# Two state-space scans on one core: 512-column steps become 1024-column steps over pairs of batches

## The chip, the cores and the metric

The kernel runs on one core of a Trainium2 chip. The metric is device time in microseconds (us). Its engines work from queues of their own and wait for each other by semaphores: TensorE (PE; PEld is its weight load) multiplies and transposes into PSUM, VectorE (DVE), ScalarE (ACT) and GpSimd (POOL) do elementwise work, SyncE (SP) issues the transfers.

## The reference

The input is 4 batches of 512 tokens with 256 channels. Four sublayers follow, each as x = x + LN(f(LN(x))):

1. a selective scan: dt = softplus(...), and for each of 16 states n, h[t] = exp(dt[t] A[n]) h[t-1] + dt[t] B[t,n] x[t], then y[t] = sum over n of C[t,n] h[t], plus D x
2. a feed-forward layer with signs of weights and inputs
3. a second selective scan of the same form, with other weights
4. a mixture of 16 experts, two per token, and a shared expert

The layer norm takes each token's mean and variance over the 256 channels. Since a layer norm's output has mean zero, the mean of the residual stays that of the input; the kernel keeps it in mean_in and takes it off before the last sublayer's router, and adds it again near the end.

## The kernel before

A block of channels is 128 partitions, so 256 channels are two halves (H = 2), and a half of a batch is a tile of 128 x 512. Stages before a scan (norm, transposition, projections, softplus, u = dt * x, transposition back to tokens) run over the four batches in turn, each batch one stage behind the one before it; in_turn writes that order out, and every engine goes through the same list of stages. The functions stage of each engine (L421, L779, L978, L1030) hold what that engine does in each.

A scan then has 64 steps (STEPS), batch by batch and 16 states per batch, and each step two units, one per half. For a unit:

- ScalarE writes the decay, an exponential of 128 x 512 (L878), into a ring of four tiles. For each step it also scales by B, per token: an identity of 128 x 128 for three of the batch's four chunks of 128 tokens, and the fourth chunk's 128 x 256 inputs themselves (L868). DIAGONAL = 3 is that number. These input parts run two steps ahead of the decays (AHEAD), in a ring of four.
- TensorE makes the scan's input in a PSUM bank: for three chunks a product with the scaled identity (L1153, an fp32 product is two instructions), for the fourth a transposition (L1155). There are four such banks.
- VectorE scans 512 columns (L574) from the decay and the PSUM bank into a ring of eight states.
- GpSimd multiplies the state by C, a row replicated over the partitions that SyncE loads per step (L976, L307).
- TensorE transposes the product and sums it in PSUM over the states (L1176), six units behind its input work (SUM_LAG). At each batch's first state it adds the skip term D x (L1172).

VectorE copies a finished batch's sum out of PSUM during the next batch (y_out, L554) and takes its statistics (y_stat_part, L540), for all batches but the last. That one's statistics are taken after the scan (L482), and ScalarE's normalisation reads it from PSUM (last_y).

The scan of each engine stands behind all its stages before it. It starts when all four batches' inputs are there: ScalarE waits for all step sizes and copies (L881 to L886), VectorE makes the diagonal of D first (L566), TensorE waits for all copies (L1183). The function centre (L397) takes mean_in off the residual, 16 operations on VectorE before the first scan. After a scan the list first_y holds the order of the statistics (y_stat) and normalisations (y_add).

Of the kernel before, what the change touches and what calls it, by code (L numbers as in the profile page):

```python
# [4 lines left out]
F32 = mybir.dt.float32  # L5
# [22 lines left out]
UNITS = N * H  # L28
STEPS = BATCH * N
STATE_RING, ABAR_RING, CREP_RING, V_RING, B_RING = 8, 4, 4, 4, 4  # L30
# [3 lines left out]
SUM_LAG = 6  # L34
DIAGONAL = 3
# [7 lines left out]
def sandwich_kernel(nc, x, eye, a_log, d_skip, w_in, w_dt, b_dt, gamma, beta, weight, bias, alpha,  # L43
# [3 lines left out]
    with ctx:  # L47
# [13 lines left out]
        state = arena[:, 2 * H * T:2 * H * T + STATE_RING * SEQ].rearrange("p (r t) -> p r t", r=STATE_RING)  # L61
# [4 lines left out]
        ring_end = 2 * CREP_RING * SEQ  # L66
# [4 lines left out]
        abar = rings[:, CREP_RING * SEQ:(CREP_RING + ABAR_RING) * SEQ].rearrange("p (r t) -> p r t", r=ABAR_RING)  # L71
# [86 lines left out]
        silu = sb("silu", [P, 2, INTER])  # L158
        gated = sb("gated", [P, 2, 2 * INTER])
        gatedT = sb("gatedT", [P, 2, 4, P])  # L160
# [8 lines left out]
        bank = [ctx.enter_context(nc.psum_tensor(f"bank{i}", [P, 512], F32)) for i in range(8)]  # L169
# [28 lines left out]
        dt_ready, u_ready, u0_ready = sem("dt_ready"), sem("u_ready"), sem("u0_ready")  # L198
# [36 lines left out]
        first_y = [("y_stat", 0), ("y_stat", 1), ("y_stat", 2), ("y_add", 0), ("y_add", 1), ("y_stat", 3), ("y_add", 2)]  # L235
# [14 lines left out]
        def last_y(c):  # L250

            return ysum_of[(Q - 1) % 2][c % CQ // 2][:, c % 2 * D:(c % 2 + 1) * D]
# [8 lines left out]
        def _(sp):  # L261
# [38 lines left out]
            def load_c(l, s):  # L300

                b, n = s // N, s % N
                if n == 0:
                    sp.wait_ge(c_stored[b], 16 * (l + 1))
                if s >= CREP_RING or l:
                    sp.wait_ge(hc_ready, l * BATCH * UNITS + H * (s + 1 - CREP_RING))
                sp.dma_start(crep[:, s % CREP_RING, :], c_rows[l][n, b * SEQ:(b + 1) * SEQ].partition_broadcast(P))\  # L307
                  .then_inc(crep_loaded[s % CREP_RING], 16)
# [17 lines left out]
            sp.wait_ge(state_free, 2 * BATCH * UNITS)  # L326
# [25 lines left out]
        def _(dve):  # L352
# [28 lines left out]
            def scale(name, q):  # L381
# [5 lines left out]
                if name != "x_norm":  # L387
# [8 lines left out]

            def centre(q):  # L397

                for c in range(q * CQ, (q + 1) * CQ):
                    done(dve.tensor_scalar(X[:, c, :], X[:, c, :], mean_in[:, c:c + 1], None, ALU.subtract))  # L400
# [20 lines left out]
            def stage(name, q, l):  # L421
# [27 lines left out]
                elif name == "err":  # L449

                    if k == 0:
                        ffn_weights()
                    elif k < Q - 1:
                        centre(k - 1)
# [12 lines left out]
                elif name == "dt":  # L467
                    settle()
# [6 lines left out]
                elif name == "u_turn":  # L475
                    if k == Q - 1:
                        for b in range(2, Q):
                            centre(b)
                elif name == "y_stat":
                    if q == Q - 1:  # L480
                        dve.wait_ge(state_free, l * BATCH * UNITS)
                        stat(tok_a, q, y_sum=True)  # L482
                elif name == "y_add":
                    scale(name, q)
# [39 lines left out]
            def ssm_weights(l):  # L524
# [3 lines left out]
                dve.tensor_scalar(a_sb[l][:, :, :], a_sb[l][:, :, :], -1.0, None, ALU.mult).then_inc(a_ready, 1)  # L528
# [7 lines left out]
            def y_stat_part(l, b, j):  # L536

                if j < CQ:
                    dve.wait_ge(ysum_free, l * H * (Q - 1) + H * b + j // 2 + 1)
# [9 lines left out]
            def y_out(l, b):  # L549

                dve.wait_ge(state_free, l * BATCH * UNITS + (b + 1) * UNITS)
# [5 lines left out]
            def scan(l):  # L557

                settle()
                base = l * BATCH * UNITS  # L560
                for q in range(Q):
                    dve.wait_ge(c_stored[q], 16 * (l + 1))
                dve.wait_ge(utr_copied, (l + 1) * Q * 2)
                dve.wait_ge(btok_copied, l + 1)
                for h in range(H):
                    dve.tensor_scalar(d_diag[:, h, :], ident[:, :], dskip_sb[l][:, h:h + 1], None, ALU.mult).then_inc(d_ready, 1)  # L566
                for s in range(STEPS):
                    for h in range(H):
                        u = s * H + h
                        dve.wait_ge(b_ready, base + u + 1)  # L570
                        dve.wait_ge(abar_ready, base + u + 1)
                        if u >= STATE_RING:
                            dve.wait_ge(state_free, base + u + 1 - STATE_RING)
                        dve.tensor_tensor_scan(state[:, u % STATE_RING, :], abar[:, u % ABAR_RING, :], bank[u % B_RING][:, :],  # L574
                                               0.0, ALU.mult, ALU.add).then_inc(h_ready, 1)
                    if s >= N and s % N == 2:
                        y_out(l, s // N - 1)
                    elif s >= N and s % N in (4, 6, 8, 10, 12):
                        y_stat_part(l, s // N - 1, (s % N - 4) // 2)
# [173 lines left out]
        def _(act):  # L753
# [10 lines left out]
            def normalise(name, q, l):  # L764
# [4 lines left out]
                for c in range(q * CQ, (q + 1) * CQ):  # L769
                    y = last_y(c) if name == "y_add" and q == Q - 1 else mix(c) if name == "m_norm" else src[:, c, :]  # L770
# [8 lines left out]
            def stage(name, q, l):  # L779
# [21 lines left out]
                elif name == "b_cols":  # L801
                    if l == 0 and q == 0:
                        for i in range(2):
                            act.wait_ge(ld_ssm[i], 32)
                            act.activation(a_sb[i][:, :, :], a_sb[i][:, :, :], ACT.Exp).then_inc(a_exp_ready, 1)
                elif name == "pre":
# [15 lines left out]
                elif name == "dt":  # L822
                    if l == 0 and q == 2:
                        act.wait_ge(fsign_in, 2)
# [614 lines left out]
```

## Time and profile before

| what | value |
|---|---|
| timed, median of 3 runs | 724.18 us (722.69 to 725.13) |
| span of the profiled execution, first to last instruction | 713.3 us |
| time outside that span, against the median | 10.9 us |
| TensorE busy | 640.6 us, 90% |
| VectorE busy | 542.7 us, 76% |
| ScalarE busy | 526.5 us, 74% |
| GpSimd busy | 443.4 us, 62% |
| mean granted TensorE clock | 0.949 |

The profiled execution's own time is known by its span alone; the median's other 10.9 us lie before the first and after the last instruction. The first scan runs from 57.6 to 218.6 us of the span, the second from 309.2 to 471.0. Busy shares are means over stages; what a wait costs is read from the instructions' order in time. A granted clock of 1.00 is 2.4 GHz, 0.50 is 1.2 GHz.

### The profile page before, as it was taken

The numbers are of one execution on the slowest core, as the hardware profiler recorded it, in microseconds if no ns is written. First come the engines' busy times: TensorE is split into PE (matmuls) and PEld (weight loads), VectorE is DVE, ScalarE is ACT, GpSimd is POOL, SyncE is SP. The second block draws the span as 40 slices with busy tenths as digits, with TensorE's granted clock in tenths as the row PEclk, the third lists the DMA queues.
The fourth block names the chain that finished last, engine by engine and source line by source line (L and its number), as shares of the span: only waits on it lengthen the run. The fifth ranks groups of instructions, "written<-read, shape, count | busy, mean of one in ns | idle before, by whom it ended". The sixth has DMA issues, their size and how long they took to land.

```text
span 713.3 us, 13062 instructions
## 1 busy us (share of the span) xinstructions
PE 640.6 (90%) x4408; PEld 550.0 (77%) x4409; DVE 542.7 (76%) x1030; ACT 526.5 (74%) x1295; POOL 443.4 (62%) x396
## 2 busy tenths in 40 slices
PE   4758999999994759489999999989999999999995
PEld 2348999999994423389999999988677777777684
DVE  6897999999998795969999999996932644434316
ACT  2959999999996969699999999975543562222224
POOL 0036999999998250359999999991575134333400
PEclk9959999999997869679999999999999999999998
DMA  6032555544450000134535454544123233333173
GB/s 185 7 72 80 147 143 141 145 141 143 141 149 1 0 0 6 26 98 147 159 130 155 135 149 142 147 141 151 59 97 110 74 104 105 108 105 106 55 244 118
DMA packets 57579, 77.86 MB, mean 109 GB/s; under 512 B 8112, under 2 KB 38480, under 8 KB 57520
## 3 DMA queue, kind: packets, MB, share of 16 engines
q1 hardware_dynamic: 53728, 66.75, 32.0%
q0 software_dynamic: 3792, 10.36, 4.1%
q8 instruction: 33, 0.54, 0.3%
q14 instruction: 26, 0.21, 0.1%
HBM read 58.21 MB, written 18.87 MB: 108 GB/s over the span
## 4 chain that ended last, share of the span: by engine, by line
PE 77%; DVE 10%; ACT 10%; issue 1%; POOL 1%; DMA 1%; ACTq 0%; DVEq 0%
PE bank L1153 25%; PE bank L1176 15%; PE bank L1221 12%; PE bank L1155 4%; ACT tok_a L771 3%; PE bank L1229 3%; PE bank L1230 3%; PE bank L1172 2%; PE bank L1066 2%; DVE st L373 2%; DVE arena L471 1%; PE bank L1323 1%; PE bank L1297 1%; PE bank L1289 1%; PE bank L1092 1%
## 5 line engine op out<-in xcount | busy, mean ns | idle before, releaser
L976 POOL TENSOR_TENSOR arena<-arena,rings 128x512 f32<-128x512 f32 x256 | 317.6, 1284 | 21.6 <-DVE arena L574 20.5
L574 DVE TENSOR_TENSOR_SCAN arena<-rings,bank 128x512 f32<-128x512 f32 x256 | 300.1, 1208 | 15.1 <-PE bank L1155 7.5
L1153 PE MATMUL bank<-rings,tok_a 128*128 128x128 f32 x1536 | 216.9, 278 | 4.7 <-ACT rings L868 4.7
L1153 PEld LDWEIGHTS bank<-rings,tok_a 128*128 128x128 f32 x1536 | 195.4, 195 | 5.3 <-issue 5.3
L878 ACT ACTIVATE rings<-arena,a_sb 128x512 f32<-128x512 f32 x256 | 170.1, 715 | 0.4 <-DVE arena L574 0.4
L1176 PE MATMUL bank<-ident,arena 128*128 128x128 f32 x1024 | 152.4, 273 | 1.1 <-POOL arena L976 1.1
L868 ACT ACTIVATE rings<-ident,b_tok 128x128 f32<-128x128 f32 x384 | 125.3, 393 | 0.4 <-ACT tok_a L833 0.4
L1176 PEld LDWEIGHTS bank<-ident,arena 128*128 128x128 f32 x1024 | 119.4, 141 | 1.9 <-POOL arena L976 1.8
L1016 POOL DMA_INDIRECT y_tok<-rings,dest x47 | 44.9, 955 | 85.1 <-DVE rings L715 84.8
L1155 PE MATMUL bank<-ident,rings 128*128 128x128 f32 x256 | 70.7, 276 | 0.0
L950 ACT ACTIVATE silu<-bank 128x176 f32<-128x176 f32 x47 | 14.9, 317 | 73.4 <-PE bank L1221 73.4
L715 DVE COPY rings<-bank 128x256 f32<-128x256 f32 x47 | 19.9, 424 | 63.4 <-PE bank L1230 63.4
L868 ACT ACTIVATE rings<-tok_a,b_tok 128x256 f32<-128x256 f32 x128 | 64.0, 500 | 0.0
L1221 PE MATMUL bank<-w_sb,rings 128*128 x188 | 63.4, 460 | 0.0
L991 POOL TENSOR_TENSOR arena<-arena,feat_a 128x512 f32<-128x512 f32 x8 | 13.2, 1645 | 72.8 <-DVE arena L471 72.8
L1010 POOL DMA_INDIRECT x_sorted<-tok_a,slot_u x32 | 33.1, 1035 | 29.4 <-DVE slot_u L652 19.9
L1221 PE MATMUL bank<-w_sb,feat_a 128*128 128x352 f32 x128 | 40.8, 461 | 1.6 <-DVE gated L619 1.6
L1221 PEld LDWEIGHTS bank<-w_sb,rings 128*128 128x128 f32 x188 | 32.1, 190 | 10.0
L1155 PEld LDWEIGHTS bank<-ident,rings 128*128 128x128 f32 x256 | 37.0, 145 | 0.0
L921 ACT ACTIVATE silu<-bank,x_scale 128x176 f32<-128x176 f32 x32 | 13.0, 407 | 31.5 <-PE bank L1221 28.5
L1221 PEld LDWEIGHTS bank<-w_sb,feat_a 128*128 128x128 f32 x128 | 24.0, 190 | 13.5 <-DVE gated L619 2.2
L619 DVE SCALAR_TENSOR_TENSOR gated<-bank,x_scale,silu 128x176 f32<-128x176 f32 x32 | 12.4, 398 | 27.1 <-ACT silu L921 26.9
(179 smaller groups left out, 942.0 us busy)
## 6 DMA issues: line engine op xcount, KB each, us to landing
rings<-c_rows SPq DMA_DIRECT2D x128, 256.0 KB, 3.4
w_sb<-w SPq DMA_DIRECT2D x18, 352.0 KB, 4.3
x_sorted<-zeros SPq DMA_DIRECT2D x47, 128.0 KB, 3.4
rings<-x_sorted SPq DMA_DIRECT2D x47, 128.0 KB, 2.0
arena<-w SPq DMA_DIRECT2D x2, 2048.0 KB, 12.7
residual<-x SPq DMA_DIRECT2D x4, 512.0 KB, 5.8
tok_a<-y_tok SPq DMA_DIRECT2D x4, 512.0 KB, 7.5
w_sb<-y_tok SPq DMA_DIRECT2D x4, 512.0 KB, 8.4
```

The costliest lines, as they stand in the source:

```text
L574: dve.tensor_tensor_scan(state[:, u % STATE_RING, :], abar[:, u % ABAR_RING, :], bank[u % B_RING][:, :], 0.0, ALU.mult, ALU.add).then_inc( ...
L771: act.activation(dst[:, c, :], y, ACT.Identity, scale=rstd[:, c:c + 1], bias=shift[:, c:c + 1])\
L868: ins = act.activation(dst, src, ACT.Copy, scale=b_tok[:, c, n:n + 1])
L878: act.activation(abar[:, u % ABAR_RING, :], dtT[:, h, b * SEQ:(b + 1) * SEQ], ACT.Exp, scale=a_sb[l][:, h, n:n + 1]).then_inc(abar_ready, 1)
L976: pool.tensor_tensor(s, s, crep[:, k % CREP_RING, :], ALU.mult).then_inc(hc_ready, 1)
L1010: pool.indirect_dma_start(out=x_sorted, out_offset=bass.IndirectOffsetOnAxis(ap=slot_u[k][:, c:c + 1], axis=0), in_=tok_a[:, c, :], in_off ...
L1016: pool.indirect_dma_start(out=y_tok, out_offset=bass.IndirectOffsetOnAxis(ap=dest[:, i:i + 1], axis=0), in_=tile_y[:, i % LOADS, :], in_of ...
L1153: pe.matmul(o, tok_a[:, c, h * P:(h + 1) * P], v_ring[:, s % V_RING, j, 0:P], start=True, stop=True)
L1155: ins = pe.transpose(o, v_ring[:, s % V_RING, j, h * P:(h + 1) * P], ident[:, :])
L1176: ins = pe.matmul(y_part(b, j, h), state[:, u % STATE_RING, j * P:(j + 1) * P], ident[:, :], start=False, stop=n == N - 1, is_transpose=Tr ...
L1221: ins = pe.matmul(bank[k][:, 0:2 * INTER], xT[h], w13_sb[:, h, e, :], start=h == 0, stop=h == H - 1)
L1229: pe.matmul(ysum[o][:, 0:D], gatedT[:, k, 0, :], w2a[:, e, :], start=first, stop=False)
```

## The change

- Steps and pairs: steps no longer go batch by batch, but through the 16 states of a pair of batches, the batches in turn (batch_state). A step is one scan over both halves, 1024 columns from two joined PSUM banks (both). So that the second half starts from zero, the first column of its step size is set to 1e30 (LONG_STEP) after u is made, and its decay becomes zero; A is kept below -1e-25 (LEAST_RATE). The last step of a layer is scanned and multiplied in two halves.
- ScalarE's exponential (decays) covers one half of both batches of the pair, 1024 columns, and is issued for two steps at a time into one of two buffers of 4 x 512; the second lies in the memory of silu, gated and gatedT, joined as late. The order in its queue is: decays of a pair of steps, then the input parts of those two steps.
- GpSimd multiplies 1024 columns by the C row, read twice over (to_broadcast).
- The rings count steps now: STATE_RING, ABAR_RING, CREP_RING and V_RING 4, B_RING 2, SUM_LAG 3. The number of products per half and step is 2, and 3 in every third step (diagonals), in place of always 3.
- The scan begins on the first two batches: ScalarE issues the first decays and input parts within batch 1's stage u_turn, TensorE does batch 3's u_turn after its inputs of step 1, and VectorE makes the diagonal of D in batch 3's stage dt.
- Batches 0 and 1 are copied out and get their statistics during the second pair; batches 2 and 3 get theirs after the scan and are normalised from PSUM.
- centre is gone. In the second layer's y_add, mean_in is subtracted from the norm's shift (less_mean), one more small VectorE operation per batch.
- The sign of the feed-forward weights is taken in b_cols rather than in dt, their transposition follows in batch 0's dt, and gatedT is cleared after the second scan.

```diff
-STATE_RING, ABAR_RING, CREP_RING, V_RING, B_RING = 8, 4, 4, 4, 4
+STATE_RING, ABAR_RING, CREP_RING, V_RING, B_RING = 4, 4, 4, 4, 2
+PAIR = 2 * N
+LEAST_RATE, LONG_STEP = 1e-25, 1e30
-SUM_LAG = 6
-DIAGONAL = 3
+SUM_LAG = 3
...
+        abar_pair = [x.rearrange("p (r h t) -> p r h t", r=2, h=H) for x in
+                     (rings[:, CREP_RING * SEQ:ring_end], late[:, 0:2 * H * SEQ])]
...
-        first_y = [("y_stat", 0), ("y_stat", 1), ("y_stat", 2), ("y_add", 0), ("y_add", 1), ("y_stat", 3), ("y_add", 2)]
+        first_y = [("y_stat", 0), ("y_stat", 1), ("y_add", 0), ("y_add", 1), ("y_stat", 2), ("y_stat", 3), ("y_add", 2)]
...
+                if less_mean:
+                    done(dve.scalar_tensor_tensor(shift[:, g], mom[:, g, 0], -1.0, rstd[:, g], ALU.mult, ALU.mult))
+                    settle()
+                    dve.tensor_tensor(shift[:, g], shift[:, g], mean_in[:, g], ALU.subtract).then_inc(scale_ready, 1)
...
 # VectorE, scan(l)
+                for s in range(STEPS):
+                    dve.wait_ge(b_ready, base + s + 1)
+                    dve.wait_ge(abar_ready, H * ((base + s) // 2 + 1))
+                    if s >= STATE_RING:
+                        dve.wait_ge(state_free, base + s + 1 - STATE_RING)
+                    h_s, decay_s = state[:, s % STATE_RING, :], abar_pair[s // 2 % 2][:, s % 2]
+                    if s < STEPS - 1:
+                        dve.tensor_tensor_scan(h_s, decay_s.rearrange("p h t -> p (h t)"), both[s % B_RING][:, :],
                                                0.0, ALU.mult, ALU.add).then_inc(h_ready, 1)
...
+                    if s in (PAIR + 1, PAIR + 2):
+                        y_out(l, s - PAIR - 1)
+                    elif PAIR + 4 <= s < PAIR + 4 + 2 * (2 * CQ + 2) and s % 2 == 0:
+                        y_stat_part(l, *divmod((s - PAIR - 4) // 2, CQ + 1))
...
 # ScalarE, stage("u_turn", q, l)
+                    if q == 1:
+                        decays(l, 0)
                     for j in range(2):
                         act.wait_ge(utr_ready, k * 2 + j + 1)
                         act.activation(tok_a[:, q * CQ + 2 * j:q * CQ + 2 * j + 2, :],
                                        bank[4 + j][:, :].rearrange("p (c d) -> p c d", c=2), ACT.Copy).then_inc(utr_copied, 1)
+                    if q == 1:
...
+                        for s in range(AHEAD):
+                            input_part(l, s)
...
+            def decays(l, s):
+                b, n = batch_state(s)
+                if n == 0:
...
+                if s >= ABAR_RING:
+                    act.wait_ge(h_ready, l * STEPS + s + 2 - ABAR_RING)
+                for h in range(H):
+                    act.activation(abar_pair[s // 2 % 2][:, :, h, :],
+                                   dtT[:, h, b * SEQ:(b + 2) * SEQ].rearrange("p (r t) -> p r t", r=2), ACT.Exp,
+                                   scale=a_sb[l][:, h, n:n + 1]).then_inc(abar_ready, 1)
...
             def scan(l):
+                act.wait_ge(utr_copied, (l + 1) * Q * 2)
+                for s in range(AHEAD, STEPS, 2):
+                    decays(l, s)
+                    input_part(l, s)
+                    input_part(l, s + 1)
...
 # GpSimd, stage("dt", q, l) and product(l)
+                    pool.wait_ge(u_ready, k + 1)
+                    pool.memset(dtT[:, H - 1, q * SEQ:q * SEQ + 1], LONG_STEP).then_inc(edge_ready, 1)
...
+                    h_both = state[:, s % STATE_RING, :].rearrange("p (h t) -> p h t", h=H)
+                    c_row = crep[:, s % CREP_RING, :].unsqueeze(1).to_broadcast([P, H, SEQ])
+                    pool.tensor_tensor(h_both, h_both, c_row, ALU.mult).then_inc(hc_ready, 1)
...
 # TensorE, scan(l)
+                def inputs(s):
+                    pe.wait_ge(v_ready, base + s + 1)
+                    if s >= B_RING:
+                        pe.wait_ge(h_ready, base + s + 1 - B_RING)
...
+                pe.wait_ge(utr_copied, l * Q * 2 + 4)
+                for s in range(STEPS):
+                    inputs(s)
+                    if s == 1:
+                        stage("u_turn", Q - 1, l)
+                    if s >= SUM_LAG:
+                        total(s - SUM_LAG)
...
+def batch_state(s):
+    return s // PAIR * 2 + s % 2, s % PAIR // 2
+def diagonals(s):
+    return 3 if s % 3 == 2 else 2
```

## Rows read from the trace of the kernel before

**Rows 1.** The page, busy us (share of the span) and instructions.

```profile
PE 640.6 (90%) x4408; PEld 550.0 (77%) x4409; DVE 542.7 (76%) x1030; ACT 526.5 (74%) x1295; POOL 443.4 (62%) x396
```

**Rows 2.** Busy by window, first scan's middle: PE, PEld, DVE, ACT, POOL, clock, DMA share.

```profile
64.00:214.00 150.00, 150.00 (x1359) 150.00 (x1358) 145.25 (x150) 150.00 (x359) 147.32 (x119) 1.00 0.50 144
```

**Rows 3.** The chain that ended last, skip products of two batches: start, us.

```profile
103.72 0.89 PE bank L1172 x8
...
144.42 0.89 PE bank L1172 x8
```

**Rows 4.** Timeline, ScalarE in mid-scan: start, us from first start to last end.

```profile
119.33 1.32 ACT L878 ACTIVATE rings<-arena,a_sb 128x512 f32<-128x512 f32 x2
...
120.56 0.97 ACT L868 ACTIVATE rings<-ident,b_tok 128x128 f32<-128x128 f32 x3
...
121.43 0.49 ACT L868 ACTIVATE rings<-tok_a,b_tok 128x256 f32<-128x256 f32 x1
...
121.83 1.32 ACT L878 ACTIVATE rings<-arena,a_sb 128x512 f32<-128x512 f32 x2
```

**Rows 5.** Groups by shape: count, busy us and mean ns, idle before them.

```profile
L574 DVE TENSOR_TENSOR_SCAN arena<-rings,bank 128x512 f32<-128x512 f32 x256 | 300.1, 1208 | 15.1 <-PE bank L1155 7.5 <-issue 3.8 <-ACT rings L878 3.6
...
L878 ACT ACTIVATE rings<-arena,a_sb 128x512 f32<-128x512 f32 x256 | 170.1, 715 | 0.4 <-DVE arena L574 0.4
...
L540 DVE BATCH_NORM_STATS2 st<-tok_a 128x6 f32<-128x256 f32 x24 | 9.6, 401 | 0.0
...
L554 DVE COPY tok_a<-bank 128x512 f32<-128x512 f32 x12 | 7.6, 672 | 0.0
```

**Rows 6.** One line's instructions, a scan of 256 columns: ns min/median/max.

```profile
L626 DVE TENSOR_TENSOR_SCAN arena<-counts_sb,bank x1: 685/685/685, 498.8 to 498.8; 128x256 f32<-128x256 f32 x1
```

**Rows 7.** Timeline, starts of the first scan (44 to 63) and of the second.

```profile
44.10 1.64 POOL L991 TENSOR_TENSOR arena<-arena,feat_a 128x512 f32<-128x512 f32 x1 [4.60 <-DVE arena L471]
...
52.71 1.27 ACT L833 ACTIVATE tok_a<-bank 128x512 f32<-128x512 f32 x2 [0.94 <-PE bank L1104]
...
56.65 1.49 PE L1153 MATMUL bank<-rings,tok_a 128*128 128x128 f32 x6
...
57.55 2.33 DVE L574 TENSOR_TENSOR_SCAN arena<-rings,bank 128x512 f32<-128x512 f32 x2 [2.85 <-ACT rings L878]
...
58.14 1.49 PE L1153 MATMUL bank<-rings,tok_a 128*128 128x128 f32 x6
...
62.55 2.33 DVE L574 TENSOR_TENSOR_SCAN arena<-rings,bank 128x512 f32<-128x512 f32 x2 [0.17 <-ACT rings L878]
...
295.58 1.64 POOL L991 TENSOR_TENSOR arena<-arena,feat_a 128x512 f32<-128x512 f32 x1 [4.43 <-DVE arena L471]
...
308.78 0.42 PE L1155 MATMUL bank<-ident,rings 128*128 128x128 f32 x1
...
309.24 1.22 DVE L574 TENSOR_TENSOR_SCAN arena<-rings,bank 128x512 f32<-128x512 f32 x1 [2.88 <-PE bank L1155]
...
312.23 4.55 DVE L574 TENSOR_TENSOR_SCAN arena<-rings,bank 128x512 f32<-128x512 f32 x4 [0.27 <-ACT rings L878]
```

**Rows 8.** Timeline, GpSimd's last products of the first scan.

```profile
205.74 14.84 POOL L976 TENSOR_TENSOR arena<-arena,rings 128x512 f32<-128x512 f32 x12
```

**Rows 9.** The chain of waits at the end of the first scan: start, us.

```profile
217.33 1.22 DVE arena L574
...
218.65 1.96 DVE shift L388
...
220.63 4.04 ACT tok_a L771 x8
```

**Rows 10.** Timeline, statistics of the last batch.

```profile
221.33 1.42 DVE L373 BATCH_NORM_STATS2 st<-bank 128x6 f32<-128x256 f32 x4 [0.45 <-PE bank L1176]
```

**Rows 11.** Busy by window before the first scan's first sums, columns as in rows 2.

```profile
58.00:60.00 2.00, 2.00 (x12) 2.00 (x11) 1.88 (x2) 2.00 (x7) 1.08 (x1) 0.53 0.00 0
```

More of the change, by code:

```diff
@@ L166, in sandwich_kernel @@
         w_buf = early[:, 2 * C * D:3 * C * D].rearrange("p (h t) -> p h t", h=H)
-        bank = [ctx.enter_context(nc.psum_tensor(f"bank{i}", [P, 512], F32)) for i in range(8)]
+        both = [ctx.enter_context(nc.psum_tensor(f"both{i}", [P, H * SEQ], F32)) for i in range(B_RING)]
+        bank = [both[i // H][:, i % H * SEQ:(i % H + 1) * SEQ] for i in range(H * B_RING)]
+        bank += [ctx.enter_context(nc.psum_tensor(f"bank{i}", [P, 512], F32)) for i in range(H * B_RING, 8)]
         ysum = bank[4:6]
@@ L379, in stat, with scale @@
                 stat_of[q] = norms[0]
-            def scale(name, q):
+            def scale(name, q, less_mean=False):
                 g = slice(q * CQ, (q + 1) * CQ)
@@ L769, in normalise @@
                 for c in range(q * CQ, (q + 1) * CQ):
-                    y = last_y(c) if name == "y_add" and q == Q - 1 else mix(c) if name == "m_norm" else src[:, c, :]
+                    y = last_y(c) if name == "y_add" and q >= 2 else mix(c) if name == "m_norm" else src[:, c, :]
                     act.activation(dst[:, c, :], y, ACT.Identity, scale=rstd[:, c:c + 1], bias=shift[:, c:c + 1])\
@@ new lines, in input_part @@
+            def input_part(l, s):
+                b, n = batch_state(s)
+                if s >= V_RING:
+                    act.wait_ge(b_ready, l * STEPS + s + 1 - V_RING)
+                for j in range(CQ):
+                    c = b * CQ + j
+                    dst, src = ((v_ring[:, s % V_RING, j, 0:P], ident[:, :]) if j < diagonals(s) else
+                                (v_ring[:, s % V_RING, j, :], tok_a[:, c, :]))
+                    ins = act.activation(dst, src, ACT.Copy, scale=b_tok[:, c, n:n + 1])
+                ins.then_inc(v_ready, 1)
@@ L1001, in _ @@
                 stage(name, q, 2)
+            pool.wait_ge(h_ready, 2 * STEPS)
+            pool.memset(gatedT[:, :, :, :], 0.0).then_inc(gT_cleared, 1)
             pool.wait_ge(sorted_zeroed, 16 * TILES)
@@ L1023, in _ @@
                           ("gate", 2): 4, ("gate", 3): 10}
+            y_two_read = [False]
             def stay_busy(n, spare):
@@ L1082, in stage @@
                         b_columns(l)
-                elif name == "dt" and l == 0 and q == Q - 1:
+                elif name == "dt" and l == 0 and q == 0:
                     weight_turns()
@@ L1138, in scan @@
             def scan(l):
-                base = l * BATCH * UNITS
-                def inputs(u):
-                    s, h = u // H, u % H
-                    if h == 0:
-                        pe.wait_ge(v_ready, l * STEPS + s + 1)
-                    if u >= B_RING:
-                        pe.wait_ge(h_ready, base + u + 1 - B_RING)
-                    for j in range(CQ):
-                        o = bank[u % B_RING][:, j * P:(j + 1) * P]
-                        if j < DIAGONAL:
-                            c = s // N * CQ + j
-                            pe.matmul(o, tok_a[:, c, h * P:(h + 1) * P], v_ring[:, s % V_RING, j, 0:P], start=True, stop=True)
-                        else:
-                            ins = pe.transpose(o, v_ring[:, s % V_RING, j, h * P:(h + 1) * P], ident[:, :])
+                base = l * STEPS
+                def inputs(s):
+                    pe.wait_ge(v_ready, base + s + 1)
+                    if s >= B_RING:
+                        pe.wait_ge(h_ready, base + s + 1 - B_RING)
+                    for h in range(H):
+                        for j in range(CQ):
+                            o = both[s % B_RING][:, h * SEQ + j * P:h * SEQ + (j + 1) * P]
+                            if j < diagonals(s):
+                                c = batch_state(s)[0] * CQ + j
+                                pe.matmul(o, tok_a[:, c, h * P:(h + 1) * P], v_ring[:, s % V_RING, j, 0:P], start=True, stop=True)
+                            else:
+                                ins = pe.transpose(o, v_ring[:, s % V_RING, j, h * P:(h + 1) * P], ident[:, :])
                     ins.then_inc(b_ready, 1)
```

192 lines of the change are left out of this document (79 added, 113 removed).

## The prediction

> **What bounds it now.** I read the page's busy times first, then the busy time by window, the chain of waits, the groups by shape, and last the instructions in order of time in the two scans. The busy shares of the whole span mix stages and settle nothing [rows 1]. In the first scan's middle TensorE and ScalarE are busy all of 150 us, GpSimd 147.3 and VectorE 145.3, at full granted clock [rows 2]: four engines within 3%, so relieving one is worth little. The chain of waits names TensorE: the skip products of two successive batches start 40.70 us apart [rows 3], 2.544 us per step (one batch, one of the 16 states, both 128-channel halves). TensorE issues 11 instructions per half (6 for three fp32 products, 1 transpose, 4 summing transposes), 22 a step, and 16 skip instructions a batch: 16 x 22 + 16 = 368. 150 us for 1359 is 0.1104 each [rows 2], so 40.6: TensorE alone explains the pace. The other stages keep their order, so the sum is made in the two scans, their starts and their ends.
>
> **Costs of one new step.** TensorE: two or three products per half in turn, 20.67 instructions x 0.1106 (40.70/368) = 2.29, and 0.11 for skip products = 2.40. ScalarE: an exponential is issued every 1.23/2 = 0.615, a 128-column scaling every 0.87/3 = 0.29, a 256-column one in 0.40 [rows 4]; that is 0.84 ns per column between sizes, so 1024 columns are 0.615 + 512 x 0.00084 = 1.045 (bounds: no gain, 1.23; all of the fixed part gone, 0.86; nearest row: the slope). With 2.33 scalings of 128 and 1.67 of 256 a step takes 1.045 + 1.34 = 2.39, against 2.50. VectorE: scans of 256 and 512 columns take 685 and 1208 ns [rows 5, 6], 2.04 ns per column, so 1024 last 2.26 and issue every 2.16 (512: two in 2.33, so one each 1.11 [rows 7]; bounds 2.09 and 2.22). GpSimd: twelve products in 14.84 are 1.233 apart [rows 8]; 1024 columns lie between 2.19 and 2.47, I take 2.33. By busy time the step would fall from 2.544 to 2.40.
>
> **The wait that takes its place.** ScalarE now takes a pair's two exponentials ahead of the same pair's scalings, and those exponentials overwrite the buffer of two pairs before. They wait for the scan three steps back. The ring for inputs still has four places, but the scalings stand behind that wait in the queue and can't use them; TensorE's products, and the scan, stand behind the scalings. One lap, from the end of scan s-3 to the end of scan s+1:
> two exponentials 2.09; scalings of step s 1.38 and the last one's drain 0.10; TensorE's 12 instructions with their last matmul's end 1.60; scan s until the next is issued 2.16; scan s+1 2.26; hand-overs, 0.04 each [rows 7] (transposition ended 309.20, scan began 309.24) 0.12. Sum 9.71 for four steps, 2.43. Steps with three products lengthen the lap by 0.11 when they are first of a pair (2 more instructions, 0.11 less on ScalarE) and by up to 0.27 when second: 0.13 on average, so 9.83, or 2.457 a step. This is above every engine's busy time, so the lap decides. Its bounds: the exponentials' move it by -0.37 to +0.37, the scans' by -0.14 to +0.12, which is 5.8 and 2.2 or less a layer; GpSimd at its upper bound would set 2.47 itself, +0.8 a layer.
> Work inside laps that used to hide behind TensorE: per layer four blocks of 16 skip instructions, 7.1 [rows 3] (8 in 0.89), and on VectorE two copies-out (four of 0.6) and their statistics (eight of 0.33 and two aggregates), about 5.7 [rows 5] (issued a little closer than they last). A lap leaves TensorE some 0.7 idle and VectorE 1.2, so part is absorbed. Bounds 0 and 12.8; I take 5.8. From the third step to the end of the last scan: 62 x 2.457 + 5.8 = 158.1. Before: 218.55 - 62.55 = 156.0 [rows 7, 9]. Plus 2.0 a layer, **+4.0**.
> The state ring, the sum's lag of three steps and the C rows keep their distance in steps. The DMA engines are half busy [rows 2] with the same bytes; I cost that at nothing. SyncE still waits for batch 3's step size before the second layer's second C row, which is needed only a scan and a product later: nothing. The clearing of GpSimd's gated buffer moves from the program's first instruction to behind the second scan's sums, where GpSimd waits for row numbers anyway: nothing, or about 1 if that cover is gone. Of the small memsets of each batch's first column the one of batch 1 is on the path below.
>
> **The start.** The scan may begin after two batches, but DVE's queue still has batch 3's step size ahead of it, and TensorE's has two steps' inputs ahead of batch 3's transposes. First layer: GpSimd's product for batch 1 ends 45.74 [rows 7], the memset (not shown; 0.1 to 1.0, I take 0.3) 46.05; two exponentials 48.1; two copies 49.3 (a pair takes 1.27); scalings of steps 0 and 1 end 50.7 and 52.1; copies of batch 2 53.3. TensorE is at the half clock there, 0.53 granted [rows 11], 7 instructions in 1.49 [rows 7] (56.65 to 58.14): 12 take 2.6, so inputs end 53.4 and 56.0. The first scan so starts at 53.5, 4 us sooner than 57.55. But batch 3's transposes end at 57.3, ScalarE has stood idle for their copies, 58.6; exponentials 60.7; scalings 62.1; TensorE, which has waited 4.8 us, does 12 at the low clock, 64.9. Then the third step starts; before it did at 62.55. **+2.4**; at full clock +1.2. The second layer's chain is the same, 251.5 later (295.58 for 44.10): 316.4 for 312.23 + 2.22 = 314.45, **+1.9**. The early scans buy nothing: two steps are done and the third is late.
> Taking the mean off is free either way: sixteen VectorE operations go, but before the first scan VectorE ended by waiting for ScalarE's copies. The moved sign activation (under 1) delays an exponential that VectorE isn't yet free for.
>
> **The end.** Before, the last scan ends at 218.55, and VectorE's next small operation is held 1.96 us, until GpSimd's products are through; ScalarE's eight normalisations start at 220.63, 2.08 after [rows 9]. After, GpSimd begins the last-but-one product when its scan ends, 2.2 before the last, ends it 0.2 after that, and does two halves: 2.7 after. +0.6. Now batches 2 and 3 both get their statistics there, 1.42 [rows 10] and an aggregate each, done 6.4 after the scan; the eight normalisations end at 6.8, so only the root and scale of batch 2's come late, +0.5. In the second layer each scale has one more operation and its wait, +0.5 once. Both layers: **+2.7**.
> On the held operation the Trainium skill, SBUF — State Buffer, Who interferes with whom, says that a VectorE instruction with two SBUF inputs and a GpSimd one that reads SBUF exclude each other for the whole instruction. The trace agrees (1.96 us against some 0.16 elsewhere). By it the scans, with one input in PSUM, stay free of GpSimd, and the sum is unchanged.
>
> **Sum.** 4.0 + 4.3 + 2.7 = +11.0 on a span of 713.3; the other 10.9 of the 724.18 median lie outside the profile and stay. **735**, and a measurement can tell about 0.3%, 2.2 us.
>
> **Rivals.**
> A, faster (chance 0.16): the lap has slack that I don't see and the busiest engine sets 2.40 a step, extras included: 62 x 2.40 = 148.8, minus 7.2 a layer, with starts and ends +7.0: 717. For it: four engines each lose fixed parts. Against: the lap's terms are all measured intervals. It decides if the lap is under 9.6.
> B, no change (0.14): the skip products and copies-out fit into the laps' idle time and TensorE is back at its full clock for the third step: 735 - 11.6 - 2.4 = 721, or 727 with half of the first.
> C, slower (0.08): the 1024 column exponential saves nothing, 1.23: the lap gets 0.37 longer, 62 x 0.0925 x 2 = 11.5: 746.
> D, much slower (0.03): GpSimd reads the repeated C row at the pace of its slower products (1.64 for 512 columns [rows 7]): 3.1 a step, 62 x 0.65 x 2 = +80: 815.
> E (0.03): TensorE has short idle times in each lap, where before it had none in 150 us, and its clock falls from 2.4 to 1.2 GHz for a tenth of the scans: 0.24 a step, +30: 765. The skill's TensorE: Matmul & The Clock Gate, A second HAM failure mode, reports clocks that oscillate with such short waits between groups; no row here shows such short waits at either clock, [rows 2] has none at all.
> The forecast has 0.56.
>
> **Numbers.** Range 721 to 746: B's lower edge to C. It leaves out A, D and E. Faster by over 0.3%: A and a third of B, 0.21; within 0.3%: the rest of B, 0.09; slower 0.70.
>
> **What would show it.** Right: exponentials of 1024 columns near 1.15 long; ScalarE idle before them, released by the scan; TensorE idle before each pair's first products, released by the scalings; a step of 2.45 to 2.48 between the ends of the scan; the third scan starting near 65; two bn statistics after the last scan. Wrong: TensorE without idle time in mid-scan and skip products under 77 us apart for two batches (A), or GpSimd busy throughout (D).

## The result and the profile after

The changed kernel takes 736.36 us (median of 4 runs, 732.26 to 738.51), the kernel before 724.65 in the runs beside it: a ratio of 1.0158, 95% interval 1.0117 to 1.0200. That is slower by 1.6%, as forecast (735). Where some runs of an experiment below fell in a slower state of the chip (one of e3_both's four, two of f3_both_centre_restored's six), the time given is the median of the others, as in the ratios.

The page of the kernel after, busy times as in [rows 1]:

```profile
PE 641.3 (87%) x4234; PEld 534.6 (73%) x4237; DVE 527.8 (72%) x888; ACT 515.9 (70%) x1167; POOL 428.7 (58%) x278
```

Every engine but TensorE has less to do than before (ScalarE 11 us, GpSimd 15), and the kernel is slower. The same window as in [rows 2]:

```profile
64.00:214.00 150.00, 145.24 (x1253) 139.42 (x1252) 135.26 (x78) 139.56 (x289) 133.87 (x57) 1.00 0.45 135
```

TensorE and ScalarE were busy for all 150 us; now every engine idles for 4.8 us or more. None of them is the bound. The chain of waits (start, us) names what is:

```profile
94.27 2.30 DVE arena L571
96.57 0.02 issue
96.59 2.19 ACT rings L874 x2
98.78 1.39 ACT rings L887 x4
100.17 0.04 issue
100.22 0.71 PE both L1170 x4
100.93 0.22 PE both L1172 x2
101.15 0.45 PE both L1170 x4
101.59 0.22 PE both L1172 x2
101.81 0.87 PE bank L1199 x8
102.69 0.67 PE both L1170 x6
103.35 0.11 PE both L1172
103.46 0.67 PE both L1170 x6
104.13 0.12 PE both L1172
104.26 0.02 issue
104.28 2.30 DVE arena L571
```

A scan's end frees a buffer of decays, ScalarE's two exponentials fill it, the four scalings of the next step follow, then TensorE's inputs for both steps with a sum between them, then the pair's second scan. Call this round a lap: it covers four steps and takes 10.01 us here. From 74.58 to 133.99 the chain has six such laps, 9.90 each or 2.475 a step.

The groups by shape in the stretch 90 to 190 of the kernel after (busy, mean ns | idle before them, and who ended it) answer to [rows 5]. Instructions are counted whole here, so GpSimd's 94.4 us is more than the 91.8 that lie within the window:

```profile
L986 POOL TENSOR_TENSOR arena<-arena,rings 128x1024 f32<-128x1024 f32 x40 | 94.4, 2371 | 8.2 <-DVE arena L571 7.0
...
L571 DVE TENSOR_TENSOR_SCAN arena<-rings,both 128x1024 f32<-128x1024 f32 x20 | 45.3, 2282 | 5.7 <-PE both L1172 5.5
...
L874 ACT ACTIVATE late<-arena,a_sb 128x1024 f32<-128x1024 f32 x20 | 21.9, 1144 | 2.2 <-DVE arena L571 1.8
```

The idle times follow the lap: ScalarE waits for the scan, the scan for TensorE, GpSimd for the scan. In the two whole scans TensorE's weight load waits 31.2 us for the scalings (L887), 4.5 of them in one wait.

**Where the time went.** The profiled execution of before, 713.3 us long, was about 10 us shorter than the timed ones beside the result, whose spans (1.8 less than their times, see below) are 721 to 726. A second profile of it (f4_kernel_before_again) has 726.2. Neither stands for the median, whose span is 722.9, so the sum is made against both, in us of their spans (differences of the times before rounding):

```
stretch                              before   before, 2nd   after    against 1st, 2nd
to the third step's scan              62.6       64.5        64.5      +2.0    0.0
from there to the end of scan 1      156.0      156.7       159.9      +3.9   +3.2
to the third step in layer 2          95.9       96.1        99.0      +3.0   +2.8
from there to the end of scan 2      156.5      156.7       160.2      +3.7   +3.5
the rest                             242.3      252.2       252.0      +9.7   -0.2
sum                                  713.3      726.2       735.6     +22.3   +9.3
```

### The profile page after: what moved, and what is told of

It is laid out like the page before. It is cut to its first block, busy times and chain, and to the rows that moved or that the text cites. A ratio compares the mean times of both kernels' runs of the same rounds, so it can differ in the third digit from the quotient of the medians.

```text
span 735.6 us, 12199 instructions
## 1 busy us (share of the span) xinstructions
PE 641.3 (87%) x4234; PEld 534.6 (73%) x4237; DVE 527.8 (72%) x888; ACT 515.9 (70%) x1167; POOL 428.7 (58%) x278
## 4 chain that ended last, share of the span: by engine, by line
PE 52%; ACT 23%; DVE 19%; issue 3%; POOL 1%; DMA 0%; ACTq 0%; DVEq 0%; POOLq 0%
PE both L1248 12%; PE both L1170 11%; DVE arena L571 9%; ACT rings L874 6%; ACT rings L887 6%; PE bank L1199 4%; PE both L1172 3%; ACT late L874 3%; PE bank L1256 3%; PE bank L1257 3%; DVE st L378 2%; PE both L1082 2%; PE bank L1191 2%; ACT tok_a L773 2%; PE bank L1350 1%
## 5 line engine op out<-in xcount | busy, mean ns | idle before, releaser
L986 POOL TENSOR_TENSOR arena<-arena,rings 128x1024 f32<-128x1024 f32 x126 | 297.0, 2370 | 46.7 <-DVE arena L571 42.3
L1170 PE MATMUL both<-rings,tok_a 128*128 128x128 f32 x1192 | 183.8, 286 | 19.0 <-ACT rings L887 17.0
L1170 PEld LDWEIGHTS both<-rings,tok_a 128*128 128x128 f32 x1192 | 158.3, 197 | 32.4 <-ACT rings L887 31.2
L571 DVE TENSOR_TENSOR_SCAN arena<-rings,both 128x1024 f32<-128x1024 f32 x64 | 144.8, 2282 | 28.8 <-PE both L1172 21.6
L571 DVE TENSOR_TENSOR_SCAN arena<-late,both 128x1024 f32<-128x1024 f32 x62 | 140.5, 2282 | 18.5 <-PE both L1172 16.7
L887 ACT ACTIVATE rings<-ident,b_tok 128x128 f32<-128x128 f32 x298 | 99.3, 387 | 0.4 <-ACT tok_a L835 0.4
L887 ACT ACTIVATE rings<-tok_a,b_tok 128x256 f32<-128x256 f32 x214 | 97.6, 494 | 0.0
L1172 PE MATMUL both<-ident,rings 128*128 128x128 f32 x428 | 90.7, 278 | 0.0
L874 ACT ACTIVATE rings<-arena,a_sb 128x1024 f32<-128x1024 f32 x64 | 70.1, 1142 | 19.4 <-DVE arena L571 12.3
L874 ACT ACTIVATE late<-arena,a_sb 128x1024 f32<-128x1024 f32 x64 | 70.2, 1145 | 7.9 <-DVE arena L571 6.5
L1248 PE MATMUL both<-w_sb,rings 128*128 x188 | 63.4, 460 | 0.0
L1172 PEld LDWEIGHTS both<-ident,rings 128*128 128x128 f32 x428 | 57.0, 146 | 0.0
```

The source lines that it names most:

```text
L571: dve.tensor_tensor_scan(h_s, decay_s.rearrange("p h t -> p (h t)"), both[s % B_RING][:, :], 0.0, ALU.mult, ALU.add).then_inc(h_ready, 1)
L874: act.activation(abar_pair[s // 2 % 2][:, :, h, :], dtT[:, h, b * SEQ:(b + 2) * SEQ].rearrange("p (r t) -> p r t", r=2), ACT.Exp, scale=a_ ...
L887: ins = act.activation(dst, src, ACT.Copy, scale=b_tok[:, c, n:n + 1])
L986: pool.tensor_tensor(h_both, h_both, c_row, ALU.mult).then_inc(hc_ready, 1)
L1170: pe.matmul(o, tok_a[:, c, h * P:(h + 1) * P], v_ring[:, s % V_RING, j, 0:P], start=True, stop=True)
L1172: ins = pe.transpose(o, v_ring[:, s % V_RING, j, h * P:(h + 1) * P], ident[:, :])
```

## The experiments

The theory after the result is the lap above (L): the order "exponentials, then the same pair's scalings" on ScalarE lets one wait hold both. Rivals: the coarse units set the pace, whatever ScalarE's order (two PSUM places of 1024 columns, and scans of 2.2 us in a row), with ScalarE outside the lap (G); or TensorE's own work, 2.40 a step with skip products, is nearly the bound (W).

**Scalings ahead of the wait** (e1_inputs_first). The scalings ("input parts") of steps 2 and 3 come before the loop, and in the loop each pair's exponentials are followed by the next pair's scalings:

```
 for s in range(AHEAD, STEPS, 2):
     decays(l, s)
-    input_part(l, s); input_part(l, s + 1)
+    for i in (s + 2, s + 3):
+        if i < STEPS: input_part(l, i)
```

> The changed kernel, but ScalarE's input parts run one pair of steps ahead again: parts 2 and 3 come before the loop, and in the loop each pair's exponentials are followed by the NEXT pair's input parts. Nothing is left out. Theory L (the lap exponentials, scalings, products, scan, scan, of 9.9 us for four steps, sets the pace): TensorE no longer waits for scalings behind a waiting exponential; a step falls from 2.47 to about 2.36 in the first half of a scan, each scan by some 10 us, the kernel from 736 to 716 (712 to 722). Rival G (the coarse units set it: two PSUM places of 1024 columns and scans of 2.2 us in a row, whatever ScalarE's order): the step stays at 2.47 and the time at 736. Rival W (TensorE's work, 2.40 a step with skip products, is nearly the bound, and the wait was hiding it): 2.44 a step, 732.

Measured 716.24 (713.52 to 721.18), ratio 0.9900 [0.9864, 0.9936]. Its windows in mid-scan, against the kernel after in its own:

```profile
100.00:180.00 80.00, 79.58 (x711) 78.48 (x710) 76.59 (x48) 80.00 (x169) 76.90 (x34) 1.00 0.50 149
```
```profile
90.00:190.00 100.00, 96.86 (x838) 92.72 (x837) 91.84 (x54) 94.68 (x196) 91.84 (x40) 1.00 0.47 142
```

ScalarE goes from 94.7% to 100% busy and the step from 2.475 to 2.373 (its exponentials of every other pair start at 98.82 and 108.31, four steps apart). The chain of waits runs through ScalarE's queue alone here:

```profile
101.02 2.66 ACT rings L887 x8
103.68 2.08 ACT rings L874 x2
105.76 2.66 ACT rings L887 x8
```

The instructions are the same, their order another: the lap was the bound, and in this stretch ScalarE's work is, with TensorE (79.58 of 80 us) close behind. Both scans together get 23.2 us shorter and the parts before each another 3.0, but in the profiled execution the rest behind the second scan is 5.6 longer. There a small VectorE operation is held for 2.8 us (last section), and TensorE then works for some 10 us with a granted clock of 0.65 to 0.67.

**The second pair early** (e2_early_second_pair). ScalarE makes the exponentials and scalings of steps 2 and 3 before the copies of batch 3, for which it stood idle, and the loop begins with the third pair:

```
 elif name == "u_turn":
+    if q == Q - 1:
+        decays(l, AHEAD)
+        for s in range(AHEAD, 2 * AHEAD): input_part(l, s)
```

> The changed kernel, but ScalarE issues the second pair of steps (exponentials and input parts of steps 2 and 3) before it waits for batch 3's copies. The loop's order is as in the change. Nothing is left out. Theory L, start part: the third step starts when TensorE is through with batch 3's transposes, about 4.5 us sooner than the 64.5 of the change in the first layer and the same in the second, and the steps stay at 2.47: 736 - 9 = 727 (725 to 730). Rival (what the start gains is lost again, since the lap then starts with the first scans and ScalarE is late anyway): 733 or more.

Measured 724.88 (723.80 to 725.98), ratio 1.0002 [0.9992, 1.0012]. The third step's scan starts here behind the second, on VectorE:

```profile
55.06 4.46 DVE L571 TENSOR_TENSOR_SCAN arena<-rings,both 128x1024 f32<-128x1024 f32 x2 [3.29 <-issue]
59.53 4.46 DVE L571 TENSOR_TENSOR_SCAN arena<-late,both 128x1024 f32<-128x1024 f32 x2
```

59.53 against 64.51: 5.0 us in the first layer. In the second the stretch from scan 1 to the third step takes 93.4 for 99.0, 5.5 less. The time falls by 11.5 in all against the kernel after, just more than the 6 to 11 expected.

**Both** (e3_both).

> Both edits at once: second pair before batch 3's copies, and input parts one pair ahead of the exponentials in the loop. Nothing is left out. Theory L: 2.30 a step in the first half, third step 4.5 us sooner, 14 us less per scan: 708 (704 to 714), below the kernel before. Rival G: as e2, 727. Rival W: TensorE's work of 2.40 a step is the floor, 62 x 2.40 is 149 us a scan from the third step: 713 to 718.

Measured 706.22, ratio 0.9740 [0.9721, 0.9760]. The gains nearly add up (30.1 for 20.1 and 11.5), and the span from the third step's scan to the last is 149.1 (58.63 to 207.75) for 159.9. From 100 to 180 ScalarE is busy for 80.00 us and TensorE for 79.87: the two are level. This version beats both kernels.

**Exponentials of 512 columns** (e4_exp_512). Each exponential of 1024 columns becomes two of 512, the rest stays.

> The changed kernel with each exponential of 1024 columns split into two of 512 (one per batch), in the same place of the queue and signalled once. Nothing is left out. Theory L: the lap gets longer by 4 x 0.615 - 2 x 1.045 = 0.37 us, so 0.093 a step and 5.8 us a scan: 748 (744 to 751). Rival G (ScalarE is not in the chain that sets the pace): ScalarE's work rises to 2.57 a step, above 2.47, so that it becomes the bound by busy time alone: 0.10 a step, 748 as well; but then e1 would not have moved. Rival W: as G.

Measured 748.37 (748.01 to 748.54), ratio 1.0328 [1.0310, 1.0345]. Four exponentials issue in 2.45 to 2.51 us, where two long ones take 2.09. By the lap that is some 0.4 x 15.5 laps x 2 layers = 12, and 12.0 came out, but this is no proof of the lap. From 77.17 to 134.02 the chain of waits lies in ScalarE's queue alone, 11 pairs of 5.17 us:

```profile
92.78 2.46 ACT late L875 x4
95.23 2.66 ACT rings L889 x8
97.89 2.45 ACT rings L875 x4
```

The longer lap would give 5.15 a pair, so both limits stand at one place and G's expectation was 748 as well. The run doesn't part L from G; e1 does. The saving of the long exponential is real, so the changed kernel doesn't pay rival C's price.

**The mean's subtraction restored** (f1_centre_restored). On the changed kernel, centre is put back, and the norm's shift loses its second operation:

```
+    elif k < Q - 1: centre(k - 1)        # in "err"; centre(2), centre(3) in "u_turn"
-    scale(name, q, l == 1)
+    scale(name, q)
```

> The changed kernel with one part undone: the input's mean is again taken off the residual by 16 VectorE operations ahead of the first scan, and the norm's shift has no third operand. The prediction charges the new form 0.5 us (two small dependent VectorE operations per norm in the middle). In the changed kernel's trace VectorE stands idle for 3.29 us before the first scan and for 5.06 us before the third, so the 3.2 us of the last eight subtractions are hidden there. Theory: 0.5 to 1 us faster than the changed kernel, 735.5. Rival (the subtractions were worth taking out, since they delay the products at the start): 738 to 739.

Measured 732.86 (731.83 to 734.59), ratio 1.0096 [1.0064, 1.0128], 3.1 below the next experiment, which ran beside it and takes the changed kernel's time to 0.4 us. That is more than either theory gave: the subtraction costs nothing where it was (the third step starts at 63.65, for 64.51), but its replacement costs 2.6. From the end of scan 1 to the third step of layer 2 the changed kernel takes 99.0, this one 96.4 (223.62 to 320.00), the kernel before 95.9 and 96.1. VectorE, then GpSimd of the kernel after, behind its first scan (start, us):

```profile
224.54 0.17 DVE L393 SCALAR_TENSOR_TENSOR shift<-mom,rstd 128x4 f32<-128x4 f32 x1
224.74 1.20 DVE L395 TENSOR_TENSOR shift<-shift,mean_in 128x4 f32<-128x4 f32 x1
225.86 0.17 DVE L390 RECIPROCAL rstd<-std 128x4 f32<-128x4 f32 x1
226.06 1.10 DVE L393 SCALAR_TENSOR_TENSOR shift<-mom,rstd 128x4 f32<-128x4 f32 x1
227.20 0.65 DVE L395 TENSOR_TENSOR shift<-shift,mean_in 128x4 f32<-128x4 f32 x1
...
231.97 0.65 DVE L395 TENSOR_TENSOR shift<-shift,mean_in 128x4 f32<-128x4 f32 x1
```
```profile
224.65 1.27 POOL L978 TENSOR_TENSOR arena<-arena,rings 128x512 f32<-128x512 f32 x1
225.88 1.27 POOL L981 TENSOR_TENSOR arena<-arena,rings 128x512 f32<-128x512 f32 x1
227.11 5.49 POOL L996 TENSOR_TENSOR residual<-residual,tok_a 128x256 f32<-128x256 f32 x8
```

Operations of 128 x 4 that last 0.16 elsewhere last here until an instruction of GpSimd is over: 224.74 + 1.20 = 225.94 for 224.65 + 1.27 = 225.92, and 226.06 + 1.10 = 227.16 for 225.88 + 1.27 = 227.15. Each small operation more in this chain meets one more instruction of GpSimd. With the second one gone (VectorE of this experiment):

```profile
223.73 0.17 DVE L397 SCALAR_TENSOR_TENSOR shift<-mom,rstd 128x4 f32<-128x4 f32 x1
...
224.02 1.11 DVE L397 SCALAR_TENSOR_TENSOR shift<-mom,rstd 128x4 f32<-128x4 f32 x1
...
227.09 1.43 DVE L378 BATCH_NORM_STATS2 st<-bank 128x6 f32<-128x256 f32 x4 [0.18 <-PE bank L1210]
```

one long operation (1.11) stands for three, and batch 3's statistics wait for TensorE's sum again.

**The first scans late** (f2_inputs_after_batch_3). The scalings of steps 0 and 1 and their products stand behind batch 3's copies and transpositions again:

```
-    if q == 1:          # ScalarE's scalings of steps 0 and 1
+    if q == Q - 1:
...
+    stage("u_turn", Q - 1, l)          # TensorE, ahead of the scan's loop
     for s in range(STEPS):
         inputs(s)
-        if s == 1: stage("u_turn", Q - 1, l)
```

> The changed kernel with one part undone: ScalarE's input parts of steps 0 and 1 and TensorE's first inputs stand again behind the copies and transposes of the last batch; the first pair's exponentials stay ahead. In the changed kernel's trace the last batch's transposes wait behind the first two steps' inputs on TensorE (they start at 56.27 and their copies at 56.90, where kernel before has its copies at 52.71, 53.7 with the start's own delay of 1.0). Theory: the copies come back to about 54.1 to 55.9, then parts 0 and 1 for 2.8, exponentials 2.2, parts 2 and 3 for 2.8, TensorE 0.9: the third step's scan starts at 64.6 against 64.51, so the early scan is worth nothing and the time is 735 to 737. Rival (the early start is worth what its first scan gains, 57.55 - 54.99 = 2.6 us in each layer): 741 to 742.

Measured 735.99 (733.41 to 738.58), ratio 1.0135 [1.0099, 1.0171]: no difference from the changed kernel. The first scan is 4.6 us later (59.58 for 54.99), and the third step's starts at 63.96 against 64.51. The early scan buys nothing: in the changed kernel batch 3's transpositions stand behind the first inputs and start at 56.27, here at 52.25.

**Both, with the mean's subtraction restored** (f3_both_centre_restored).

> The fastest kernel so far (706.32: the second pair's exponentials and input parts ahead of the last batch's copies, and the input parts one pair ahead of the exponentials in the loop) with the mean's subtraction put back on VectorE. Theory: 0.5 to 1 us less than without it, 705.5. Rival (here VectorE has less idle time at the start, and the subtractions of the last two batches push the first scans): 708 to 709.

Measured 704.58, ratio 0.9699 [0.9661, 0.9738]; the interval meets e3's. Whether it gains anything there stays open, as the two didn't run side by side. Their traces show next to none of the 2.6 us: from the end of scan 1 to the third step this one takes 94.2 and e3 94.4. One small operation is gone, but another is held longer, for 2.79 us where e3's took 1.20:

```profile
214.88 2.79 DVE L397 SCALAR_TENSOR_TENSOR shift<-mom,rstd 128x4 f32<-128x4 f32 x1
```

**The kernel before, profiled again** (f4_kernel_before_again).

> The kernel before, unchanged, for a second profile. Its profiled execution spans 713.3 us while its timed ones span 722 to 724. If the stop of all engines that the changed kernel's trace shows in the shared expert's stage (ScalarE waits of 3.8 and 2.4 us that no semaphore of the core ends, about 10 us in all) belongs to neither kernel, this trace shows it too, with a span of 722 to 724. If it comes with the change, the span is 713 again and those waits are absent.

Measured 728.06 (one run), span 726.2. ScalarE's waits that no event of the core ends, in this profile (us in total, times, longest):

```profile
ACT gatedT L926 <- remote: 3.8, 1, 3.8
ACT silu L921 <- remote: 2.4, 1, 2.4
```

They stand at the same instructions in the kernel after (L930 and L925, 3.8 and 2.4) and not in the first profile of before. In that stretch of the shared expert, from 530 to 600, the first profile of before, this one and the kernel after in turn:

```profile
530.00:600.00 70.00, 69.17 (x350) 51.84 (x348) 29.05 (x88) 34.29 (x120) 27.62 (x29) 1.00 0.30 99
```
```profile
530.00:600.00 70.00, 64.05 (x299) 46.30 (x299) 24.07 (x74) 30.16 (x102) 25.09 (x27) 0.93 0.25 83
```
```profile
530.00:600.00 70.00, 64.12 (x297) 46.44 (x296) 24.99 (x73) 29.67 (x96) 28.39 (x30) 0.93 0.25 83
```

The stop occurs with both kernels: eleven of the twelve traces here have such waits in that stage, and only the first of before has none. It accounts for the 9.7 of "the rest" against the first profile, and is no part of the change's cost.

**Three scaled identities in every step**, on the changed kernel (g1_changed_3_diagonals) and on the fastest (g2_best_3_diagonals): `diagonals(s)` returns 3, where it had 2, 2, 3 in turn.

> The changed kernel with three of the four chunks as scaled identities in every step (before: two, two, three in turn), so ScalarE writes 3 x 128x128 and 1 x 128x256 for every step. Theory: every pair's lap runs scan 2.30, two exponentials 2.19, four copies 1.39 (1.29 where three are identities, by the chain), TensorE's inputs, so only the first step's copies of a pair lie on it: 0.10 us less in two thirds of 31 laps and two layers, about 4 us: 732 against 736.4. Rival (ScalarE is bound by its whole work, as its 93% busy share would suggest): 0.107 us in two thirds of 124 steps, 9 us: 727. Rival (ScalarE's copies are hidden): 736.

> The fastest kernel so far (both reorderings, the mean's subtraction back on VectorE, 706.29) with three scaled identities in every step. In its kind of loop ScalarE is busy 100% and GpSimd 97%, with products of 2.37 to 2.40. Theory: ScalarE's 0.107 us in two thirds of the steps is taken off, but GpSimd's product is the next limit 0.03 us behind: 0 to 3 us less, 704. Rival (ScalarE alone binds and GpSimd's 2.38 is stretched by others): 697 to 699. Rival (TensorE or GpSimd binds already): 706.

Measured 742.89, ratio 1.0237 [1.0213, 1.0262], and 716.77, ratio 0.9880 [0.9857, 0.9903]: 6.5 us slower than the changed kernel and 12.2 slower than the fastest, where I expected a gain. (They ran at another time; by the ratios it is 6 and 13.) Both expectations counted only ScalarE's 0.107, though the fastest kernel's own window, 64 to 200, had TensorE busy for 135.80 of 136 us. Mid-scan in the second of them, then TensorE's inputs of one half with three identities (start, us to last end) and, from the kernel after, of one with two:

```profile
64.00:200.00 136.00, 136.00 (x1233) 136.00 (x1231) 126.29 (x74) 128.88 (x273) 125.97 (x54) 1.00 0.47 142
```
```profile
121.00 0.83 PE L1187 MATMUL both<-rings,tok_a 128*128 128x128 f32 x6
121.67 0.27 PE L1189 MATMUL both<-ident,rings 128*128 128x128 f32 x1
121.78 0.83 PE L1187 MATMUL both<-rings,tok_a 128*128 128x128 f32 x6
```
```profile
97.71 0.61 PE L1170 MATMUL both<-rings,tok_a 128*128 128x128 f32 x4
98.16 0.38 PE L1172 MATMUL both<-ident,rings 128*128 128x128 f32 x2
98.38 0.61 PE L1170 MATMUL both<-rings,tok_a 128*128 128x128 f32 x4
```

A half takes 0.78 against 0.67, since a product is two instructions and a transposition one. The third identity saves 0.107 on ScalarE and costs 0.22 on TensorE. In the fastest kernel TensorE is then the bound: 22 instructions a step and the skip products are 2.54, and from 58.76 to 216.21 the 62 steps take 2.54 each, 157.5 where f3 took 149.1. (Between the scans this execution takes 2.5 less than f3's, and the operation that f3 held for 2.79 lasts 0.53 there. Behind them it takes 3.8 less, which stays unexplained.) In the changed kernel TensorE's part of the lap grows: its laps are 10.14 (94.48 to 104.62), and the scan 162.7 for 159.9. This was read off the traces after the fact; no further run tested it.

## Why the prediction was right, step by step

- **The lap sets the pace**: right, shown by e1. Terms against the trace: two exponentials 2.09 predicted, 2.19 on the chain with the last one's drain; scalings and drain 1.48 (1.39); TensorE's first step 1.60 (1.60); the scan 2.26 (2.28 long). A lap of 9.83 was 9.90. One part of the way is another than forecast: I had the lap pass through scan s (2.16 until the next is issued), but in the chain it passes beside it, through TensorE's eight summing transpositions and its inputs of step s+1, 2.22 us, or 2.45 when that step has three products. The two ways are nearly of one length, so the sum held.
- **Work inside the laps**, taken as 5.8 a layer between 0 and 12.8: 159.9 less 62 x 2.475 leaves 6.4. Steps: +4.0 predicted for both layers (158.1 less 156.0 is 2.1, rounded down to 2.0); +6.8 against the second profile, +7.6 against the first. This is the largest error of a term: 1.1 us a layer from the lap and 0.6 from the work inside it.
- **The start**, +2.4: the third step's scan starts 19.4 after batch 1's product on GpSimd; before, 18.4 and 19.0 in its two profiles. The change's part is 0.4 to 1.0. In place and order it is as forecast, but the price was too high: batch 3's transpositions were priced at the lower clock, and took 1.04 us for eight at a granted clock of 1.00 (56 to 58). The chain from batch 1's product was forecast 1.4 longer than it was. The memset, for which no row stood, took 0.10 and ended 0.16 behind the product, for the 0.3 assumed. f2 bears out the claim "the early scans buy nothing". VectorE and TensorE of the kernel after at the start:

```profile
54.99 4.46 DVE L571 TENSOR_TENSOR_SCAN arena<-rings,both 128x1024 f32<-128x1024 f32 x2 [3.29 <-issue]
64.51 4.46 DVE L571 TENSOR_TENSOR_SCAN arena<-late,both 128x1024 f32<-128x1024 f32 x2 [5.06 <-PE both L1172]
```
```profile
61.54 1.23 PE L1170 MATMUL both<-rings,tok_a 128*128 128x128 f32 x6 [4.24 <-ACT rings L887]
```

- **The clock**: behind those 4.24 idle us the third step's inputs run at the lower of the two levels again (granted 0.51 from 62 to 64; 14 instructions from 61.54 to 64.47 on the chain, 0.21 each against 0.11). In mid-scan the granted clock stays 1.00 with the short waits of every lap, each under a microsecond. Rival E fell.
- **Between the scans**, +1.9 for the start of layer 2 and +1.6 for the end of layer 1: 3.5 forecast, 2.8 to 3.0 measured. The sum is near, its parts were not: f1 shows 2.6 of it to be the second small operation, which I priced at 0.5 and besides placed "in the second layer". It acts in the middle, after the first scan (the section on the change places it wrongly too). Without it only 0.2 to 0.4 would be left for the later start and the second batch's statistics.
- **The end of layer 2**: the other 1.1 didn't appear. The rest after the second scan is 252.0 against 252.2.
- **"Taking the mean off is free either way"**: wrong. VectorE's side was costed, not where its replacement stands.
- **The other 10.9 us "lie outside the profile"**: wrong. The run's own time outside the span is 1.8 (737.38 less 735.6); the profiled execution was a short one. The total came out because both kernels have the same stop, and 10.9 was added as a whole.
- **The total** is right in part by luck: the scans were forecast 2.8 to 3.6 too low, and the start and the end of layer 2 too high, by 0.4 to 2.4 and by 1.3 (against the second profile).
- Rival A fell by the 9.90 lap; B by the 6.4 us in the laps; C by the exponential's 1144 ns; D by GpSimd's products of 2370 ns, with GpSimd busy only 91.8 of 100 us.

## What to carry to other kernels

When every engine loses work and the kernel slows, look for a closed round in the chain of waits: buffer freed, refilled, used, freed. Its length divided by the number of steps that it spans is the pace. Put work that waits for nothing ahead of the instruction that waits; here two changes of order on one engine were worth 30 us. And profile the kernel before twice before a sum is made against one execution.

## What the chip showed beside this

- Small VectorE operations with two SBUF inputs (the norms' shift) that were held at all end with an instruction of GpSimd, to 0.02 us (225.94 and 225.92; 227.16 and 227.15), in a row if several follow. One can be held over several instructions of GpSimd: in e1 one lasts 2.82 us, from 463.62 to 466.44, beside additions on GpSimd of 0.75 each that run from 460.87 to 466.43; in e3 one lasts 3.45. The reciprocal between them keeps its 0.15 to 0.17, and so do the scans their 2.28. By the Trainium skill, SBUF — State Buffer, section SBUF: two separate sides, a GpSimd instruction that starts first and reads SBUF holds the shared pair of ports, for its whole length, against a VectorE one with two SBUF inputs. The trace agrees where the ends meet. That the hold goes on over several instructions, as in e1, is this case's finding.
- From 512 to 1024 columns an exponential goes from 0.615 to 1.05 between issues, a scan from 1208 to 2282 ns, a GpSimd product from 1.233 to 2.33 between issues. The length saves 0.18, 0.13 and 0.14 per two tiles of 512.
- Executions of one kernel differ by 10 us in one place, the stop in the shared expert's stage. What causes it isn't known; its waits are put down to no engine of the core.
